# Two layers of LoRA, quantised FFN and stream mixing: where constants are loaded and where B_down is folded with the projection

**Trace summary.** How to read it: one execution, slowest core, us unless ns; L and a number is a source line. 1 busy time by engine, 2 the same in 40 slices (tenths; PEclk the granted TensorE clock), 3 DMA queues, 4 the chain that set the end, 5 groups by cost and what they waited for, 6 DMA issues and landing times.

```text
span 682.5 us, 17248 instructions
## 1 busy us (share of the span) xinstructions
PE 611.2 (90%) x5412; PEld 434.0 (64%) x5412; DVE 457.1 (67%) x2266; ACT 302.7 (44%) x720; POOL 183.1 (27%) x256
## 2 busy tenths in 40 slices
PE   6998739599999999999989999997999997999718
PEld 2444425389678768768758958955876874465304
DVE  4884558234415107947955983993796798999995
ACT  2466365244433434424324325322442443889517
POOL 5568836424303303203201211320320321000000
PEclk9999678889999999999999999997999999899959
DMA  7878943956622562462372272274236217711102
GB/s 283 327 269 277 354 155 105 236 168 201 168 71 55 117 161 54 109 167 48 83 196 50 67 197 60 62 153 120 56 94 164 59 50 217 283 48 47 47 0 93
DMA packets 72966, 93.34 MB, mean 137 GB/s; under 512 B 43180, under 2 KB 50988, under 8 KB 72756
## 3 DMA queue, kind: packets, MB, share of 16 engines
q1 hardware_dynamic: 64820, 67.26, 33.8%
q0 software_dynamic: 4224, 16.88, 9.8%
q10 hardware_dynamic: 3840, 8.13, 3.5%
HBM read 74.33 MB, written 17.92 MB: 135 GB/s over the span
## 4 chain that ended last, share of the span: by engine, by line
issue 30%; PE 27%; DVE 18%; POOL 7%; DMA 7%; POOLq 5%; ACT 4%; SPq 2%; ACTq 0%; DVEq 0%
PE p_gu L1397 10%; PE p_y L1441 6%; POOL acts L636 4%; DVE sums L1073 4%; DVE inv L1075 4%; DMA bg<-b_tab 4%; DVE hr L1076 3%; PE p_y L1397 3%; POOLq L584 3%; PE p_y L1670 2%; DMA a0f<-in_a 1%; POOL xs L629 1%; PE p_a L1463 1%; SPq L432 1%; DVE tab_out L1202 1%
## 5 line engine op out<-in xcount | busy, mean ns | idle before, releaser
L636 POOL TENSOR_TENSOR acts<-prod,acts 128x256 f16<-128x256 f32 (+1 forms) x88 | 65.3, 743 | 305.9 <-ACT acts L712 305.2
L1441 PE MATMUL p_y<-wd,acts 128*128 128x512 f16 (+1 forms) x528 | 118.1, 379 | 0.0
L1397 PE MATMUL p_gu<-xs,wg 128*128 128x256 f16 (+1 forms) x768 | 97.2, 278 | 15.2 <-DMA bg<-b_tab 7.9
L1076 DVE TENSOR_TENSOR hr<-hr,inv 128x48 f32<-128x48 f32 (+1 forms) x588 | 100.2, 210 | 0.0
L1075 DVE RECIPROCAL inv<-sums 128x12 f32<-128x12 f32 (+1 forms) x588 | 98.0, 208 | 0.0
L1397 PE MATMUL p_gu<-xs,wu 128*128 128x256 f16 (+1 forms) x768 | 97.9, 279 | 0.0
L1073 DVE TENSOR_REDUCE sums<-hr 128x12 f32<-128x48 f32 (+1 forms) x588 | 97.2, 206 | 0.7
L1157 DVE SCALAR_TENSOR_TENSOR prod<-p_gu,sil 128x256 f32<-128x256 f32 x64 | 27.2, 425 | 104.8 <-ACT sil L756 102.1
L1397 PEld LDWEIGHTS p_gu<-xs,wg 128*128 128x128 f16 (+1 forms) x768 | 74.0, 103 | 25.2 <-issue 16.8
L1441 PEld LDWEIGHTS p_y<-wd,acts 128*128 128x128 f16 (+1 forms) x528 | 50.3, 98 | 56.5
L1397 PEld LDWEIGHTS p_gu<-xs,wu 128*128 128x128 f16 (+1 forms) x768 | 73.6, 103 | 7.9
(11 more groups left out here) (195 smaller groups left out, 908.4 us busy)
## 6 DMA issues: line engine op xcount, KB each, us to landing
bg<-b_tab POOLq DMA_DIRECT2D x36, 344.0 KB, 7.7
bg<-b_tab SPq DMA_DIRECT2D x32, 344.0 KB, 6.4
ad<-a_tab SPq DMA_DIRECT2D x64, 88.0 KB, 2.4
ag<-a_tab SPq DMA_DIRECT2D x72, 64.0 KB
bd<-b_tab SPq DMA_DIRECT2D x64, 67.0 KB, 2.3
xT<-in_xT SPq DMA_DIRECT2D x4, 1024.0 KB, 8.6
base_tok<-room SPq DMA_DIRECT2D x14, 256.0 KB, 9.9
stage<-in_b1t SPq DMA_DIRECT2D x4, 816.0 KB, 10.6
```

The costliest lines, as they stand in the source:

```text
L636: pool.tensor_tensor(acts[0:m, 1, f, :], prod[0:m, (par * FT + f) % 2, :], acts[0:m, 0, f, :], ALU.subtract).then_inc(act_lo, 1)
L1076: yield nc.vector.tensor_tensor(h, h, inv[:, tiles].unsqueeze(3 if rows else 2).broadcast_to(shape), ALU.mult)
L1397: nc.tensor.matmul(slot[0:m, tab, :], w[:, sw, i, f * P:f * P + m], xs1[:, par, sx, i, :], start=(k == 0 and i == 0), stop=(k == 2 and i = ...
L1441: nc.tensor.matmul(p_y[:, t, :], acts[0:m, sx, i, t * P:(t + 1) * P], wd[0:m, sw, i, :], start=(i == 0 and k == 0), stop=False)
```

**Timings so far.**

| what | value |
|---|---|
| time, median of 3 runs | 683.18 us (678.35 to 684.28) |
| the profiled execution | 684.05 us, span 682.5 us |
| mean granted TensorE clock | 0.947 |
| TensorE busy | 611.2 us, 90% |
| VectorE, ScalarE, GpSimd busy | 67%, 44%, 27% |
| first product of the second layer's first step | 136.12 us |

**Reference program.**

```python
# layer 0
x = x + ffn0(x @ W.T + b + lora(x, A0[slot0], B0[slot0]))        # ffn0: 4-bit weights, dequantised, columns permuted
# layer 1: per batch b of 32 tokens an adapter slot
gate = x @ W_gate.T + 0.5 * (x @ A_gate[slot].T) @ B_gate[slot].T
up   = x @ W_up.T   + 0.5 * (x @ A_up[slot].T)   @ B_up[slot].T
act  = silu(gate) * up
y    = act @ W_down.T + 0.5 * (act @ A_down[slot].T) @ B_down[slot].T
# stream mixing of y (4 streams of 128)
r = rsqrt(mean(y * y) + eps)
logits = r * (y @ [W_res; W_pre; W_post].T) + base               # 24 columns: "proj"
H_res = sinkhorn(logits[:16], 50 rounds); H_pre, H_post = softmax(...)
out = x + mix(y, H_res, gate) + outer(H_post, (H_pre @ streams(y)) @ W_branch)
```

**Patch.** Three things move. The loads of the constants (B_down, gate, proj, base, branch) go from behind the load of piece 12 to behind the load of piece 15. The split of proj goes from chunk 1 to the end of chunk 2 on ScalarE, and that of B_down to the last tile of chunk 3; VectorE takes both low halves after the first layer. The product B_down with proj goes from chunk 3 to behind the first gate and up tile of step 0, into another PSUM tile (`p_m2`), and its split and its store follow there. ScalarE also waits for the first layer's last product before it issues the first loads of W_down.

```diff
--- before.py
+++ after.py
@@ -326,8 +326,7 @@
 
             def folded_bd():
 
-                return p_t[:, 2 * T0 * 2:, :].rearrange("p a r -> p (a r)")[:, 0:2 * NPROJ].rearrange(
-                    "p (q j) -> p q j", j=NPROJ)
+                return p_m2[:, 0:2 * NPROJ].rearrange("p (q j) -> p q j", j=NPROJ)
 
             ld_wd = [sem(f"ld_wd{b}") for b in range(2)]
             wd_hi, wd_lo = sem("wd_hi"), sem("wd_lo")
@@ -453,18 +452,13 @@
                         load_x(2 + k // 4)
                 for k in range(TABLES, 2 * TABLES - STAGES):
                     load_piece(k + STAGES)
-                    if k == TABLES:
-                        load_consts()
+                load_consts()
                 tables_stored(sp)
                 sp.wait_ge(z_ready, 4)
                 sp.wait_ge(ld_small, SMALL * 16)
                 gather(sp, 0, (table_ag,))
                 sp.wait_ge(s_lo, 2 * TABLES)
                 gather(sp, 0, (table_bg,), (0, SP_BG))
-                sp.wait_ge(bdp_lo, 1)
-                for q in range(2):
-                    sp.dma_start(b1_tab[8 * q:8 * q + 8, :, :, B1W:B1T].rearrange("s r h n -> (s r) h n"),
-                                 bdp[:, q]).then_inc(wr_bdp, 16)
                 for s, n in ((ld_q, KT), (ld_const, 4), (ld_small, SMALL)):
                     sp.wait_ge(s, n * 16)
                 sp.wait_ge(x1, N0 * KT)
@@ -477,6 +471,10 @@
                     wait(sp, td_ps, n)
                     wait(sp, y_ps, n * T1)
                     if n == 0:
+                        sp.wait_ge(bdp_lo, 1)
+                        for q in range(2):
+                            sp.dma_start(b1_tab[8 * q:8 * q + 8, :, :, B1W:B1T].rearrange("s r h n -> (s r) h n"),
+                                         bdp[:, q]).then_inc(wr_bdp, 16)
                         sp.wait_ge(wr_bdp, 2 * 16)
                     for shift in range(2):
                         gather(sp, n, (table_ad[shift], table_bd), (shift * G1 // 2, (shift + 1) * G1 // 2))
@@ -768,6 +766,10 @@
                             if f == 10:
                                 y_out(n - 1)
                         if first:
+                            if f == 1:
+                                act.wait_ge(bdp_ps, 1)
+                                nc.scalar.activation(bdp[:, :, 0, :], folded_bd(), ACT.Identity,
+                                                     scale=INV).then_inc(bdp_hi, 1)
                             if f in (1, 4, 7, 10):
                                 wn_high(f // 3)
                             if f in (1, 2):
@@ -897,9 +899,9 @@
                             piece_high(k)
                             k += 1
                         out_up(c, o)
-                        if o == 0 and c == N0 - 1:
-                            act.wait_ge(bdp_ps, 1)
-                            hi(bdp[:, :, 0, :], folded_bd(), bdp_hi, scale=INV)
+                        if o == KT - 1 and c == N0 - 1:
+                            act.wait_ge(ld_bdn, 16)
+                            hi(bdn16[:, 0], bdn[:], bdn_hi)
                         if o == 1 and c == N0 - 1:
                             a_high(0)
                         if o == 2 and c == N0 - 1:
@@ -907,11 +909,6 @@
                         if o == 1 and c + 1 < N0:
                             t_high(c + 1)
                         if o == 1 and c + 2 < N0:
-                            if c == 1:
-                                act.wait_ge(ld_const, 4 * 16)
-                                hi(proj16[:, 0], proj[:], proj_hi)
-                                act.wait_ge(ld_bdn, 16)
-                                hi(bdn16[:, 0], bdn[:], bdn_hi)
                             a0_high(c + 2)
                         if o == 2 and k < 2 * TABLES:
                             piece_high(k)
@@ -919,9 +916,12 @@
                     if c + 2 < N0:
                         x_high(c + 2)
                     if c == N0 - 2:
+                        act.wait_ge(ld_const, 4 * 16)
+                        hi(proj16[:, 0], proj[:], proj_hi)
                         nc.scalar.activation(gsig[:, 0:1], gate[:, 0:1], ACT.Exp, scale=-1.0).then_inc(gate_e, 1)
                         act.preload_act_table_set("silu_and_others")
 
+                act.wait_ge(o_ps, N0 * KT)
                 load_wn(0)
                 load_wd(0)
                 load_wd(1)
@@ -980,6 +980,8 @@
 
                 def wd_low(c):
                     dve.wait_ge(wd_hi, c + 1)
+                    if c == 2:
+                        dve.wait_ge(wr_bdp, 2 * 16)
                     pieces = slice(c * DT_PIECE, (c + 1) * DT_PIECE)
                     nc.vector.scalar_tensor_tensor(wd[:, 1, pieces, :], wd_stage(c), SCALE, wd[:, 0, pieces, :],
                                                    ALU.mult, ALU.subtract).then_inc(wd_lo, 1)
@@ -1158,6 +1160,10 @@
                                                        gate_up_slot(f)[0:m, 1, :], INV,
                                                        sil[0:m, (par * FT + f) % 2, :], ALU.mult,
                                                        ALU.mult).then_inc(prods, 1)
+                        if n == 0 and f == 1:
+                            dve.wait_ge(bdp_hi, 1)
+                            nc.vector.scalar_tensor_tensor(bdp[:, :, 1, :], folded_bd(), INV, bdp[:, :, 0, :],
+                                                           ALU.mult, ALU.subtract).then_inc(bdp_lo, 1)
                         if n == 0 and f in (1, 4, 7, 10):
                             wn_low(f // 3)
                         if n == 0 and f in (1, 2, 7, 9):
@@ -1324,14 +1330,10 @@
                     if c == N0 - 1:
                         gates()
                         first_low()
-                        dve.wait_ge(bdp_hi, 1)
-                        lo(bdp[:, :, 1, :], folded_bd(), bdp[:, :, 0, :], bdp_lo, scale=INV)
                     for n in range(KT):
                         if n == 1 and c + 1 < N0:
                             x_a_parts(c + 1)
                         if n == 1 and c + 2 < N0:
-                            if c == 1:
-                                fold_low()
                             a0_low(c + 2)
                         if k < 2 * TABLES:
                             piece_low(k)
@@ -1340,6 +1342,7 @@
                         x_low(c + 2)
                 take_a(0)
                 low_a(0)
+                fold_low()
 
                 for n in range(N1):
                     step(n)
@@ -1432,6 +1435,18 @@
                                                   proj16[:, sp, k, :], start=(k == 0 and f == 0 and s == 0),
                                                   stop=(k == KT - 1 and s == 2), skip_group_check=True)
                     mm.then_inc(wn_ps, 1)
+
+                def fold_b_down():
+
+                    pe.wait_ge(bdn_lo, 1)
+                    pe.wait_ge(proj_lo, 1)
+                    for q in range(2):
+                        for n, (sw, sp) in enumerate(PASSES):
+                            for i in range(KT):
+                                mm = nc.tensor.matmul(folded_bd()[:, q, :], bdn16[:, sw, i, q * P:(q + 1) * P],
+                                                      proj16[:, sp, i, :], start=(n == 0 and i == 0),
+                                                      stop=(n == 2 and i == KT - 1))
+                    mm.then_inc(bdp_ps, 1)
 
                 def down(n, par, first):
                     def act_w(t, i):
@@ -1497,6 +1512,8 @@
                     pe.wait_ge(got_bg_pool, (n + 1) * (G1 - SP_BG) * 32)
                     for f in range(FT):
                         gate_up(n, par, f)
+                        if first and f == 0:
+                            fold_b_down()
                         if f == 6:
                             x_a(n + 1, 1 - par)
                         if first and f in (3, 6, 9):
@@ -1617,16 +1634,6 @@
                 for c in range(1, N0):
                     x_g(c, 0)
                     transposes(c)
-                    if c == N0 - 1:
-                        pe.wait_ge(bdn_lo, 1)
-                        pe.wait_ge(proj_lo, 1)
-                        for q in range(2):
-                            for n, (sw, sp) in enumerate(PASSES):
-                                for i in range(KT):
-                                    mm = nc.tensor.matmul(folded_bd()[:, q, :], bdn16[:, sw, i, q * P:(q + 1) * P],
-                                                          proj16[:, sp, i, :], start=(n == 0 and i == 0),
-                                                          stop=(n == 2 and i == KT - 1))
-                        mm.then_inc(bdp_ps, 1)
                     x_g(c, 1)
                     lora(c, 0)
                     lora(c, 1)
@@ -1634,7 +1641,6 @@
                         x_a0(c + 1)
                     else:
                         pe.wait_ge(t_f, N0)
-                        pe.wait_ge(bdp_lo, 1)
                         x_a(0, 0)
```

(1 more changed line is left out.)

**Outcome.** Run time went down by 1.3%.

The changed kernel takes 673.85 us (median of 4 runs, 670.79 to 675.73) against 681.91 us before (median of the 4 runs taken beside it); the ratio is 0.987 with a 95% interval of 0.983 to 0.991. The profiled execution took 675.73 us, span 674.1 us. In a second comparison on another occasion the same kernel took 673.43 us against 683.72 us, ratio 0.983 (0.979 to 0.988). So the change saves 8 to 10 us.

What follows compares the result with a forecast made beforehand. The prediction took the first layer's chain of waits through the constants' transfer as the bound: 10.6 + 2.5 - 1, about 12 us off 683.2, gives 671.0 us, 8 times in 10 between 666.5 and 676.5.

Steps and rivals of the forecast that it cites:

- this wait is on the path: First layer, third token chunk: ScalarE's 13.0 us wait for the constants' transfer lies on the chain of waits, so it counts.
- loads of the constants behind the last piece: Constants go out ahead of the adapter gathers (11.69 us); if the queue is less full there, the gathers are in time.
- the bg gathers move forward with the rest: Before the second layer's first step: bg gathers start when the last piece is split, which moves forward; wait 6.8 us before.
- the store of the folded B_down has slack: Second layer's first step: the later store has slack, since its readers come at the end of that step; no size given.
- ScalarE stands at the third chunk: First layer: at its third token chunk ScalarE stands 13.0 us on the constants' transfer, where proj's high half is taken.
- the sum over TensorE's losses: First layer: TensorE's savings of 10.6 us and 2.5 us, less 1 us, give about 12 us less.
- TensorE's idle time of 10.6 us: First layer, third token chunk: TensorE loses 10.6 us behind ScalarE and VectorE; the change should save all of it.
- 2.5 us of slow products: Right behind TensorE's idle time: 16 products took 1.89 us against 1.06 later; with the next products 2.5 us saved.
- 1 us for weight pieces that might land late: First layer: weight pieces 10 and 11, sent into a crowded queue, may arrive about 1 us later than ScalarE wants them.

**Why the prediction was right, and which terms of its sum were not.**

**The main cause.** ScalarE no longer stands 13.0 us for the transfer of the constants in the middle of the first layer. With that wait moved alone, by a few lines in the order of ScalarE and VectorE and with loads and product as before, the kernel took 673.59 us against 683.07, ratio 0.986, the gain of the whole change. With the product for the folded B_down moved alone and the wait kept (12.2 us in that trace), it took 681.5 us, ratio 0.997. With the changed kernel's loads put back to their old place it took 673.3 us, ratio 0.986. So of the parts of the change one counts. ScalarE's added wait in front of the first loads of W_down is absent from the first of these runs too, and the gain does not need it. The size is read from ScalarE's split of chunk 3's A rows, the first work that both kernels have behind the wait: it started 21.68 us behind the mark (chunk 1's group of 16 adapter products on TensorE) before, and 12.27 us after. That is 9.4 us sooner: 13.0 us of the old wait, less 4.7 us of a wait that came in its place, plus 1.1 us for the two splits that moved away.

**What was forecast right.** That this wait is on the path. That loads of the constants behind the last piece cost nothing that can be measured: base is issued in 0.52 us there, 5.91 before, and SyncE's half of the gathers of bg (the adapters' B rows for step 0) is issued 2.0 us later behind the last piece, yet with the loads put back the first product of step 0 came equally soon, 54.26 us and 54.29 us behind the mark. That the bg gathers move forward with the rest. That the store of the folded B_down has slack: TensorE's lead over the kernel before is 8.40 us ahead of that store's readers and 8.39 us at 220 us. The forecast also said that ScalarE stands at the third chunk; in ScalarE's own order it is the second, and only TensorE's 10.6 us fall into the third. The time of 673.85 us lies in the range of 666.5 to 676.5 us, 2.9 us above the forecast of 671.

**The step that was mis-sized: the sum over TensorE's losses.** The prediction added TensorE's idle time of 10.6 us and 2.5 us of slow products behind it, 13.1 us, and took off 1 us. TensorE's wait fell from 10.63 to 1.46 us, 9.2 saved. The slow products gave nothing: the 16 products gained 0.82 us, but the wait for VectorE in front of the next ones grew from 0.85 to 2.55 us, the granted clock fell to 0.50 again there, and 12 products behind it took 3.94 us and not 3.34. Together that is 7.7 us and not 13.1. TensorE ended the first layer 9.6 us sooner all the same (49.03 us behind the mark, 58.62 before): it gained the other 1.9 us mostly in the last chunk, which the product for the folded B_down had left. So the total of 12 us came close to the measured 8 to 10 partly by luck: the 5.4 us that the sum had too much met gains that it did not have, these 1.9 us and 1.6 us between the last weight piece and step 0.

**What stood in its place.** The start of step 0 isn't set by TensorE, which stood 3.1 to 8.9 us there in every trace. Step 0 begins when the gathers of bg have landed, and they are not issued before VectorE has split the last of 16 weight pieces. From the mark this split ended 46.35 us later before, and 36.75 us later after the change: 9.6 us. From there to the first product of step 0 it took 19.11 and 17.54 us, and between 17.2 and 19.0 us in six more traces. So the stretch became 11.2 us shorter; step 0 gave 0.66 us back, since it now holds the product for B_down (0.80 us). That makes 10.5 us between the two traces, of which 2.1 us do not show in the profiled times because the changed kernel's execution reached the mark later, ahead of all that was changed.

**The delay that was forecast of another kind.** The prediction took off 1 us for weight pieces that might land late. What held ScalarE was GpSimd: it stood 4.7 us for the copies of chunk 3's A rows, which in the kernel before lay hidden beneath the wait for the constants. Taking this wait away, by splitting the A rows behind a later piece, shortened TensorE's two waits from 4.0 to 2.5 us and let it end the first layer 2.2 us sooner, but VectorE's last split came no sooner (36.97 us behind the mark, 36.83 without it), and the time stayed at 674.13 us beside 673.43 of the unaltered change. Only then did a late piece show, with 2.2 us of ScalarE's waiting.

**Why VectorE did not come sooner there.** With the A rows split later, VectorE reached the split of piece 13 3.1 us sooner, and lost that in this one instruction: it took 4.84 us beside three additions of GpSimd, 3.73 us together. A split of one piece takes 1.58 us where GpSimd does not add, and up to 2.65 us where one addition lies ahead of it. The Trainium skill says in "SBUF — State Buffer", section "SBUF: two separate sides", that VectorE instructions with two SBUF inputs and GpSimd's contend for one port pair, an exclusive lock where the loser waits for the whole of the other's instruction. The traces agree: 3.4 us of the additions were still to come when the long split began, and it took 3.3 us more than 1.58. It stood behind three additions there, not behind one. A VectorE chain that runs earlier may meet more additions, and then ends no earlier.

**What stays open.** In the run with the later split, 18.97 us pass from the last piece to the first product, and 17.47 in the change. ScalarE issues the first loads of W_down when TensorE ends the first layer, 10.1 us behind the last piece there and 12.4 in the change, so they share more of the time with bg. The Trainium skill says in "DMA: Bandwidth & Descriptors", section "Issuing engines are not separate DMA queues", that transfers of all issuing engines end on the same 16 DMA engines and interleave. That alone does not account for it: with GpSimd's copies moved first, the loads also came 10.1 us behind the last piece, and the first product came after 17.29 us. No run held those loads back, so the cause stays open. The worth of the product's move with its split and store, 1.6 us, is at the edge of its interval (0.995 to 1.000). The two kernels that store the folded B_down ahead of step 0 took 19.11 and 18.56 us from the last piece to the first product, and five of the other six 17.21 to 17.62 us; no run separates the store from the product.

**What to carry to other kernels.**

A wait for a transfer in the middle of an engine's fixed order costs all the work that stands behind it, so put it where its result is first needed; where the load is issued mattered nothing as long as it landed by then. When such a wait is taken away, look in the same trace for the next semaphore that the engine would have met: the wait for GpSimd's copies was there to be read, for the copies ended 5 us into the 13, and the gain is about the difference. And sum the gain on the chain that starts the next stage (here VectorE's last split and the gathers behind it), not on the idle time of the busiest engine: TensorE ended the first layer 3.4 us later in one variant and 2.2 us sooner in another, and the time was the same within its noise in both.

**What the runs showed of the hardware.**

- Issuing a load of 12 KB took 5.91 us of SyncE's time while the DMA engines were full (busy share 1.03 from 78 to 86 us), and 0.52 us at a quieter time (0.73 from 95 to 98 us).
- Sixteen small copies of GpSimd took 5.0 us at one place and 12.9 us when started 8 us earlier; the cause was not isolated.
- VectorE's split of one weight piece took 1.58 us with no addition of GpSimd ahead of it, up to 2.65 us behind one, and 4.84 us behind three.
- Eight profiled executions reached the mark between 70.66 and 72.77 us, 2.1 us apart, a fifth or more of the change's gain, though the edits act behind it: a stretch within the trace tells more than its whole span.
